# Storing split pairs earlier in SyncE's order, issuing the landing loads from GpSimd, and spreading the gates from three bf16 parts

**Profile.** One profiled execution on the slowest core, in us unless ns is written; L12 is line 12 of the kernel. 1 busy time (PEld: TensorE's weight loads), 2 busy tenths in 40 slices (PEclk: granted clock), 3 DMA queues, 4 the chain that ended last, 5 costly groups with the idle time before them and its releaser, 6 DMA issues.

```text
span 1677.1 us, 22937 instructions; the slowest of 8 cores (1658.8 to 1677.1 us)
## 1 busy us (share of the span) xinstructions
PE 1600.0 (95%) x7360; PEld 728.5 (43%) x7360; DVE 991.2 (59%) x1027; ACT 701.7 (42%) x960; POOL 802.0 (48%) x414
## 2 busy tenths in 40 slices
PE   7879999999799999999999899999999999999997
PEld 3334444444344444444444355444444444444443
DVE  1785627577575848686855343646464655555556
ACT  3544335453435343635352224444444444444442
POOL 1694344456454736665743435444444444443431
PEclk9989999999999999999999899999999999999998
DMA  9005355455545434546469603333233333332331
GB/s 272 35 26 127 80 116 157 135 160 148 135 135 157 135 111 129 167 132 184 121 210 296 208 8 120 113 101 114 101 113 107 110 111 112 103 120 98 123 112 51
DMA packets 109589, 213.55 MB, mean 127 GB/s; under 512 B 10528, under 2 KB 51872, under 8 KB 107680
## 3 DMA queue, kind: packets, MB, share of 16 engines
q1 hardware_dynamic: 81584, 157.38, 30.8%
q10 hardware_dynamic: 27888, 54.71, 12.0%
HBM read 176.40 MB, written 35.65 MB: 126 GB/s over the span
## 4 chain that ended last, share of the span: by engine, by line
PE 65%; DVE 13%; DMA 8%; issue 7%; ACT 3%; POOL 2%; SPq 1%; ACTq 1%; DVEq 0%; POOLq 0%
PE pb L726 54%; PE pb L675 7%; DMA pa<-xT 3%; DMA ring<-hgd 2%; PE pb L745 2%; PE pb L738 1%; DVE pa L1242 1%; POOL ring L1414 1%; DVE ch L1118 1%; DVE wf L1189 1%; DVE ch L1129 1%; DMA wf<-wu 1%; DVE pa L1235 1%; DVE pa L1245 1%; DVE ch L1086 1%
## 5 line engine op out<-in xcount | busy, mean ns | idle before, releaser
L726 PE MATMUL pb<-xs,ring 128*128 128x512 f16 x6048 | 1335.1, 382 | 25.8 <-POOL ring L1414 19.0
L726 PEld LDWEIGHTS pb<-xs,ring 128*128 128x128 bf16 x6048 | 593.8, 98 | 748.9 <-issue 52.9
L1414 POOL TENSOR_TENSOR ring<-wf,ring 128x1024 bf16<-128x1024 f32 x244 | 573.4, 2355 | 658.8 <-ACT ring L1056 650.5
L1056 ACT ACTIVATE ring<-wf 128x1024 bf16<-128x1024 f32 x244 | 254.3, 1048 | 194.5 <-DVE wf L1222 48.0
L1086 DVE TENSOR_TENSOR ch<-ch,pb 128x512 f32<-128x512 f32 x96 | 65.8, 686 | 321.0 <-PE pb L726 226.9
L675 PE MATMUL pb<-ring,btb 128*128 128x512 bf16 x768 | 179.1, 384 | 11.4 <-DMA ring<-hgd 11.4
L834 ACT ACTIVATE ch<-pb 128x512 f32<-128x512 f32 x104 | 61.7, 593 | 246.9 <-PE pb L726 243.6
L675 PEld LDWEIGHTS pb<-ring,btb 128*128 128x128 bf16 x768 | 75.7, 99 | 105.2 <-issue 17.3
L1414 POOL TENSOR_TENSOR pa<-pa 128x512 f16<-128x512 f32 x64 | 90.9, 1440 | 61.5 <-ACT pa L901 61.5
L1110 DVE TENSOR_TENSOR ch<-ch 128x512 f32<-128x512 f32 x64 | 72.7, 1136 | 46.9 <-ACT ch L861 41.2
L1118 DVE SCALAR_TENSOR_TENSOR ch<-ch 128x512 f32<-128x512 f32 x64 | 57.1, 892 | 56.9 <-ACT ch L807 56.9
(11 more groups left out here) (116 smaller groups left out, 965.0 us busy)
## 6 DMA issues: line engine op xcount, KB each, us to landing
wf<-wu SPq DMA_DIRECT2D x142, 512.0 KB, 4.5
ring<-hgd ACTq DMA_DIRECT2D x64, 512.0 KB, 4.4
out<-ch SPq DMA_DIRECT2D x64, 256.0 KB, 3.5
ch<-xT SPq DMA_DIRECT2D x62, 256.0 KB, 6.4
xd<-pa SPq DMA_DIRECT2D x112, 128.0 KB, 2.7
xs<-xd SPq DMA_DIRECT2D x14, 1024.0 KB, 15.9
aux<-btu SPq DMA_DIRECT2D x32, 256.0 KB, 5.3
pa<-xT ACTq DMA_DIRECT2D x32, 256.0 KB, 4.9
```

The lines of the kernel that those rows point to most:

```text
L726: mm = tensor.matmul(bank[b][:], w[:, ks(kt)], xc(j, kt, lo_x), start=(start and kt == 0 and n == 0), stop=(stop and kt == 7 and n == 2), ...
L1056: scalar.activation(hilo(i)[0], wb[ROLE[c, u][SOURCE[name]]], AF.Copy).then_inc(act_w.up("hi", i), 1)
L1414: pool.tensor_tensor(dst, src, hi, ALU.subtract).then_inc(mark.up(*key_of), 1)
```

**Starting point.**

| what | value |
|---|---|
| time, median of 3 | 1680.23 us (1675.31 to 1700.53) |
| the profiled execution's own time | 1678.69 us |
| its span, slowest core | 1677.1 us (others 1658.8 to 1675.1) |
| TensorE busy | 1600.0 us, 95% |
| VectorE, ScalarE, GpSimd busy | 59%, 42%, 48% |
| mean granted clock of TensorE, slowest core | 0.981 |
| DMA, mean over the span | 127 GB/s |

**Computes.**

```python
xn = layernorm(x)                                    # over the last axis
r  = sigmoid(xn @ Wa.T + ba);  i = sigmoid(xn @ Wx.T + bx)
a  = exp(-8 * softplus(-Lam) * r)
u  = sqrt(1 - a**2) * (i * xn)
h  = scan over tokens of h = a * h + u
logits = xn @ Wr.T + br                              # 8 experts
probs  = softmax(logits);  e = argmax(probs);  w = max(probs)
y  = (xn @ A[e].T) @ B[e].T / 64 * w                 # rank 64
out = x + h + y
```

**Change tried.** It has three parts. The steps `keep` move from ahead of product r+3 (and r+5) to behind product r+2 (and r+4), which in SyncE's order is ahead of that item's own stores and residual loads. The landing loads are issued by GpSimd instead of ScalarE, one item earlier. The gates are split by VectorE into three bf16 parts that add up to the f32 value, TensorE turns them to rows (24 rows: three parts of eight experts) against a bf16 identity, ScalarE copies them out of PSUM as bf16, and each of the eight spreadings of a stage is one bf16 matmul with a constant 24-row matrix of zeros and ones.

```diff
         q = AT[c, 0, "P1"]
-        put(before, q, "gates", c, 1)
+        put(before, q - 1, "gates", c, 1)
+        put(before, q - 1, "turn", c, 0)
+        put(before, q + 1, "turn", c, 1)
         for n in range(8):
-            put(after, q + n - 1, "rows", c, n)
             put(before, q + n, "gated", c, n)
...
-            put(before, r + 3, "keep", s, 0)
-            put(before, r + 3, "keep", s, 1)
-            put(before, r + 5, "keep", s, 2)
-            put(before, r + 5, "keep", s, 3)
+            put(after, r + 2, "keep", s, 0)
+            put(after, r + 2, "keep", s, 1)
+            put(after, r + 4, "keep", s, 2)
+            put(after, r + 4, "keep", s, 3)
             if kt < 7:
-                put(late, r + 4, "land", s + 1)
+                put(late, r + 3, "land", s + 1)
...
+    GT = [ch[12 + tb][:].bitcast(BF16)[0:24, 0:512] for tb in range(2)]
+    WHO = pa[:, 2560:2816].bitcast(BF16)
...
+    def third(tb, p):
+        return bass.AP(g3[tb], 8 * p, [[96, 128], [24, 4], [1, 8]])
... TensorE
-                q.wait_ge(dve_g["rows", c, n])
+                tb, kb = GATED[n]
+                q.wait_ge(act_g["turn", c, tb], dve_x["who"])
                 q.wait_ge(dve_g["gated", c, n - 2] if n > 1 else dve_g["lt", c, n])
+                tensor.matmul(bank[GB[n % 2]][:], WHO[0:24, ks(kb)], GT[tb], start=True,
+                              stop=True, skip_group_check=True).then_inc(
+                    pe_gate.up("rows", c, n), 1)
+            elif k == "turn":
+                c, tb = a
+                q.wait_ge(dve_g["parts", c, tb], act_g["logits", c, tb], dve_x["identh"])
                 for j in range(4):
-                    mm = tensor.matmul(bank[GB[n % 2]][:, ks(j)], GX[n % 2][:, ks(j)], ident[:],
-                                       start=True, stop=True, skip_group_check=True)
-                mm.then_inc(pe_gate.up("rows", c, n), 1)
+                    mm = tensor.matmul(bank[RB[tb]][0:24, ks(j)], g3[tb][:, j * 24:j * 24 + 24],
+                                       identh[:], start=True, stop=True, skip_group_check=True)
+                mm.then_inc(pe_gate.up("turn", c, tb), 1)
... ScalarE: its branch for "land" is removed, and this one added
+            elif k == "turn":
+                c, tb = a
+                q.wait_ge(pe_gate["turn", c, tb])
...
+                scalar.activation(GT[tb], bank[RB[tb]][0:24, :], AF.Copy).then_inc(
+                    act_g.up("turn", c, tb), 1)
... VectorE: its branch for "rows" is removed; constants, and the end of gates()
+                vector.tensor_copy(identh[:], ident[:]).then_inc(dve_x.up("identh"), 1)
+                vector.tensor_copy(
+                    WHO[0:24, :].rearrange("p (e r) -> p e r", e=8),
+                    bass.AP(ofp, 0, [[8, 24], [1, 8], [0, 64]])).then_inc(dve_x.up("who"), 1)
...
+        vector.tensor_copy(third(tb, 0), g4(g_g[tb])).then_inc(dve_g.up("part", c, tb, 0), 1)
+        q.wait_ge(dve_g["part", c, tb, 0])
+        vector.tensor_tensor(g4(g_c2), g4(g_g[tb]), third(tb, 0), ALU.subtract).then_inc(
+            dve_g.up("rest", c, tb), 1)
+        q.wait_ge(dve_g["rest", c, tb])
+        vector.tensor_copy(third(tb, 1), g4(g_c2)).then_inc(dve_g.up("part", c, tb, 1), 1)
+        q.wait_ge(dve_g["part", c, tb, 1])
+        vector.tensor_tensor(third(tb, 2), g4(g_c2), third(tb, 1), ALU.subtract).then_inc(
+            dve_g.up("parts", c, tb), 1)
... GpSimd
+            elif k == "land":
+                s = a[0]
+                hh, kt = s // 8, s % 8
+                if kt == 0:
+                    q.wait_ge(pe_spread[hh, 1])
+                else:
+                    q.wait_ge(*[done["pair", s - 1, m] for m in (2, 3)
+                                for done in (act_x, pool_x)])
+                for tb in range(2):
+                    col = 1024 + tb * 512 + hh * 256
+                    src = xT[:, col:col + 256].rearrange("(h k p) n -> k p h n", h=2, k=8)
+                    pool.dma_start(tiles(2 * tb, 1), src[kt]).then_inc(
+                        land_in[tb].up("land", s, by=16), 16)
```

More of the change, by code:

```diff
@@ L287, in program @@
     sel_d = din("selr", [128, 8])
+    of_d = din("of_part", [128, 8])
     out = nc.dram_tensor("out", [D, S], F32, kind="ExternalOutput").ap()
@@ L302, in program @@
     selr = sb("selrf", [128, 8])
+    ofp = sb("of_part_s", [128, 8])
+    identh = sb("identh", [128, 128], BF16)
+    g3 = [sb(f"g3_{tb}", [128, 96], BF16) for tb in range(2)]
     brb = sb("brbf", [128, 32])
@@ L399, in program @@
           (3, 1): ch[7][:], (2, 0): ch[8][:], (3, 0): ch[9][:]}
-    LG, GX = (ch[10], ch[11]), (ch[12], ch[13])
+    LG = (ch[10], ch[11])
+    GT = [ch[12 + tb][:].bitcast(BF16)[0:24, 0:512] for tb in range(2)]
+    WHO = pa[:, 2560:2816].bitcast(BF16)
     SG = [ch[14][:].bitcast(BF16), ch[15][:].bitcast(BF16)]
@@ L670, in y @@
                     elif kb == 0:
-                        q.wait_ge((act_g["logits", c, 0], act_g["logits", c, 1],
+                        q.wait_ge((act_g["turn", c, 0], act_g["turn", c, 1],
                                    dve_g["gated", c, 6], dve_g["gated", c, 7])[blk])
@@ L909, in scalar_program @@
                 for t, d, name in ((lam, lam_d, 0), (selr, sel_d, 0), (brb, brb_d, 0),
-                                   (ba, ba_d, 0), (bx, bx_d, 0), (ident, id_d, "ident")):
+                                   (ba, ba_d, 0), (bx, bx_d, 0), (ofp, of_d, 0),
+                                   (ident, id_d, "ident")):
                     scalar.dma_start(t[:], d).then_inc(id_in.up(name, by=16), 16)
@@ L986, in scalar_program @@
                                  ).then_inc(st_in[j].up("later", n, by=16), 16)
[L987 to L999, removed]
             elif k == "build":
@@ L1016, in scalar_program @@
                     act_g.up("logits", c, tb), 1)
+            elif k == "turn":
+                c, tb = a
+                q.wait_ge(pe_gate["turn", c, tb])
+                if c:
+                    q.wait_ge(dve_r["sx", 0, 7, 3], y_out[3][0, 7])
+                else:
+                    q.wait_ge(*split_of(0, 3, 7))
+                scalar.activation(GT[tb], bank[RB[tb]][0:24, :], AF.Copy).then_inc(
+                    act_g.up("turn", c, tb), 1)
             elif k == "gates":
@@ L1341, in vector_program @@
                 gates(vector, q, *a)
[L1342 to L1354, removed]
             elif k == "gated":
@@ L1408, in gates @@
                                     ALU.mult).then_inc(dve_g.up("gates", c, tb), 1)
+        q.wait_ge(dve_g["gates", c, tb])
+        if c:
+            q.wait_ge(pe_gate["turn", 0, tb])
+        vector.tensor_copy(third(tb, 0), g4(g_g[tb])).then_inc(dve_g.up("part", c, tb, 0), 1)
[7 more added lines that the diff above has]
+            dve_g.up("parts", c, tb), 1)
     def pool_program(pool):
@@ L1531, in _prep_shared @@
         "selr": selr,
+        "of_part": np.pad(np.tile(np.eye(8, dtype=f32), (3, 1)), ((0, 104), (0, 0))),
     }
```

**Estimate beforehand.** The prediction took TensorE, busy 1600 of 1677 us, to bound the kernel. From 1680 us it took 15 for the gates and 6 for pairs and landings, giving 1659 us, range 1642 to 1678.

**Effect.** About level: a run takes 0.23% more time than it did.

| | before | after |
|---|---|---|
| median of 14 executions | 1678.99 us | 1680.49 us |
| ratio of after to before | | 1.0023, 95% interval 1.0014 to 1.0032 (about 4 us) |
| profiled execution's own time, its span | 1678.69, 1677.1 us | 1680.65, 1679.0 us |
| mean span of the 8 cores in that trace | 1670.2 us | 1673.3 us |
| TensorE, VectorE, ScalarE, GpSimd busy | 1600.0, 991.2, 701.7, 802.0 us | 1595.1, 994.2, 700.4, 813.0 us |

What follows compares the result with a forecast made beforehand.

Steps and rivals of the forecast that it cites:

- 15 us for the gates: TensorE, both stages: net 9.7 us less work plus 5 us of avoided waits, together about 15 us off.
- 6 us for the rest: Pair stores and landings, off TensorE's path: of some 25 us of waits and clock loss, 6 us counted as gained.
- spreading the gates by single bf16 matmuls: TensorE: 16 spreadings at 0.89 us each, 14.2 us, become sixteen single matmuls at 0.22 us each, 3.5 us.
- the turns: Four turns of gates into rows on TensorE: four more short matmuls each, 0.25 us a turn, 1 us in all.
- the copies' 8.2 us of waits: TensorE's waits for VectorE's copies replicating the gates: they go, but new small operations and a ScalarE copy leave 5 gained.
- this work lies on the path in both stages: Whole kernel: TensorE, busy 1600 of 1677 us, is the bound, so removing its work or ending its waits counts.
- earlier landings relieve VectorE: VectorE's 28.2 us of waits for landings: asking one item earlier, by an engine with slack, should remove most.
- The 11.4 us of waits for gated rows: TensorE, second stage: waits for the gated rows' reloads, whose issue shares ScalarE's stream with landings; within the 25 us.
- My slow case: GpSimd: 32 issues at 1 to 2 us ahead of weight residues add 30 to 40 us delay; about 1692 us.
- work off the path: Pair stores, grouped with the landings: off TensorE's path, so only what reaches TensorE counts; no separate size given.

**Why the prediction was wrong.**

The prediction was 1659 us, by 15 us for the gates and 6 us for the rest. The kernel took 1680.49 us against 1678.99, ratio 1.0023 (1.0014 to 1.0032). Main cause: the gates' saving is real on TensorE, but in stage 0 the weight for the next product comes no sooner, so that TensorE waits 3.3 to 5.0 us for it and then runs slower; with the gates' part alone the mean span moved by 0.0 and -0.2 us. The pair stores, put ahead of residual loads on the same queue, add a loss of their own (7.5 and 7.2 us alone).

- **That spreading the gates by single bf16 matmuls takes work off TensorE: right.** A spreading went from 0.89 to 0.32 us, the turns cost about 0.33 us each where I had estimated 0.25, and the gate stretches went from 66.9 to 62.1 us in stage 0 and from 59.3 to 54.3 us in stage 1. Of the copies' 8.2 us of waits I had counted 5 as gained; 3.8 us of new waits took their place, so 4.4 were.
- **That this work lies on the path in both stages: the step that failed.** I called TensorE the bound of the whole kernel from its 95% busy share and counted every microsecond taken off it. In stage 1 that was nearly so: 4.2 us reached the end. In stage 0 the weight preparation on ScalarE and GpSimd behind the scaled rows had about 2.5 us of slack (residue ready at 256.35 us, product at 258.88 on one core) and moved up by only 3.1 us when TensorE arrived 8.9 us earlier, 2.9 of either being a head start from before the gates. On the mean of eight cores, counted from the first logits product, TensorE reached the first item that is fetched from the gated rows at 84.0 instead of 88.6 us and the residue was ready at 90.3 instead of 89.1. TensorE then stood 3.33 us on that core and ran the next product at a mean granted clock of 0.78. The stretch that holds stage 0's gates and the two items behind them took 98.0 us, 96.3 before; in all kernels with the gates' part it is 97.0 to 98.0, in all without 93.1 to 96.3. With the gates' part alone in the kernel, twice, the mean span moved by -0.2 us (within 2.0) and 0.0 us (within 1.7); the ratios of whole times, 0.9986 (0.9853 to 1.0119) and 0.9957 (0.9894 to 1.0020), are wider and don't exclude some us of gain. The share of a span is an average; the wait that would grow next stood on no row that I had read.
- **That earlier landings relieve VectorE: wrong.** Its wait for them was 28.2 us and became 34.5 (mean over the cores 25.2 and 30.1). The 11.4 us of waits for gated rows, which I had put in the second stage, lie in the first (near 459, 532 and 881 us). The fetches do gain (these waits went to 2.5 us on the slowest core, and from 7.6 to 0.5 as the mean of six cores), and the stretch from there to the last fetched item ahead of the second spread is 3.3 us shorter. (In a spread TensorE replicates the tokens' means and scales from diagonal matrices that VectorE makes.) But TensorE's wait for the second spread's diagonals went from 4.0 us (5.7 with the gates alone) to 8.0, and the stretch up to it from 44.5 to 47.9 us. The two cancel in the changed kernel. With the landings alone changed the mean span grew by 4.0 (within 2.3) and 3.5 us (within 1.4).
- **My slow case, that 32 issues on GpSimd hold the residues, 30 to 40 us on that engine: mis-sized.** At 1 to 2 us each they would be 32 to 64 us, not 30 to 40. An issue took 0.72 us, 23 us in all, and giving the landings back to ScalarE regained nothing. The mechanism does act once: two issues ahead of a residue for which VectorE waits made that wait 5.41 us instead of 3.33, and with 1.5 us more in VectorE's own operations this is the 3.4 us at the second spread.
- **What I did not weigh at all: where the pair stores stand in SyncE's queue.** I took them for work off the path. Alone they cost 7.5 (within 3.4) and 7.2 us (within 2.5), in the later half of stage 0. Four stores of 128 KB now go out ahead of the residual loads of two blocks; the first of these landed 8.6 us after its issue instead of 4.2, VectorE waited, and TensorE waited for VectorE's addition (9.4 us per core behind the second spread, 4.6 before). Putting ten of the 64 groups of stores back behind those loads made that landing 5.3 us, took VectorE's waits for such loads from 5.8 to 1.9 us per core and 2.5 us of TensorE's with them, and brought the kernel from 1.0023 to 1.0001 (0.9976 to 1.0027) of the one before, measured on another chip; putting all back brought it to 0.9988 (0.9957 to 1.0019). That the stores are the changed kernel's 4 us is therefore likely, not shown.

On that queue the Trainium skill, page "DMA: Bandwidth & Descriptors", section "Two DMAs through the same engine are not ordered", says that within one queue of one DMA engine descriptors start in order. The 8.6 and 5.3 us above agree with it. The same page of the Trainium skill, section "Issuing engines are not separate DMA queues", says that DMAs started by different engines run on the same 16 DMA engines and interleave. That VectorE's wait for landings did not shrink on GpSimd's own queue (28.2 and 34.5 us) fits it, but does not show it.

Still open: the parts do not add. Measured singly they come to 0, +3.5 to 4 and +7 us, together to +4. It may be that the singles were measured on chips where fetches of gated rows kept TensorE waiting less (1.1 to 3.2 us per core with the gates or the stores alone, 7.6 in the kernel before), so that the landings' gain could not show there; that is argued, not shown, and gates and stores together had 4.6 us of it on one of those chips. Nor is it known what the landings' two changes, the engine and the earlier item, do each by itself. And two products behind the second spread wait for additions even with all stores given back.

**What to carry to other kernels.**

Before counting time taken off the busiest engine, find for the next few products behind it when each of their other inputs is ready; the least slack among them bounds what the saving can be worth there, and only stretches where that engine hardly waits (here stage 1, 4.2 of 5.0 us) pay nearly in full. Bulk stores that nobody waits for belong behind loads that someone does, on each queue: an issue that never blocks its engine can still delay what is issued behind it. And cut the trace by the busiest engine's own marks: equal work between marks shows which part of a change acts in which stretch, even where whole times are too noisy.

**What I had not expected of the hardware.**

- A wait can cost TensorE more than its length. In the changed kernel 96 matmuls behind a wait of 5.06 us took 23.81 us (0.248 each, mean granted clock 0.87), and in the kernel before 168 behind one of 2.24 us took 36.42 us (0.217 each, clock 1.00). Waits near 2 us went either way: behind 1.97 us 96 matmuls took 22.57 us on one core, behind 1.89 us they took 20.88 on another. Between the gate stretches the added idle time was 9.0 us and the added loss by the granted clock about 6.
- The same VectorE subtraction of two SBUF tensors (128x1024, f32, `pa<-pa`) took 1.20 us at least and 3.14 us at most in one trace. Another of the same size (`wf<-wf`) took 7.54 to 7.57 us once, near 370 us, on all eight cores of each of the five traces with the landings on GpSimd, and on no core of the six others. It began during a landing's issue and ended 1.09 us behind the last of three GpSimd residues in a row (24 cores measured). The Trainium skill, page "SBUF — State Buffer", section "SBUF: two separate sides", says that VectorE operations with two SBUF inputs and GpSimd operations that read SBUF exclude each other on a shared pair of ports. The traces fit it: on core 0 of the changed kernel the subtraction took 3.13 us from 677.50 us on, and a GpSimd residue ran from 676.98 to 679.55. The 7.55 us show besides that VectorE can be held over several GpSimd operations, not one. No wait of TensorE could be tied to this.
- An issue on GpSimd shows as 0.72 us of busy engine, one on ScalarE as 0.475 us of its queue, and the landing itself took 5.8 us from its issue instead of 4.9 (medians of the slowest cores).
